# Joining the shared expert to projection and dispatch, and cutting the routed rows of a mixture-of-experts layer into 39 tiles of 128

**Profiler page.** How to read it: one execution, slowest core, us unless ns; L and a number is a source line. 1 busy time by engine, 2 the same in 40 slices (tenths; PEclk the granted TensorE clock), 3 DMA queues, 4 the chain that set the end, 5 groups by cost and what they waited for, 6 DMA issues and landing times. The chain is left out here.

```text
span 3877.4 us, 64555 instructions
## 1 busy us (share of the span) xinstructions
PE 3141.0 (81%) x17124; PEld 2463.7 (64%) x17154; DVE 2730.1 (70%) x4971; ACT 2179.1 (56%) x4442; POOL 1590.7 (41%) x1820
## 2 busy tenths in 40 slices
PE   6678994339999940199999978999999999899677
PEld 4456662339999930177777866777777777687543
DVE  6589995635555559666662408999999999834287
ACT  3378881126666622265665427888888888622243
POOL 4300000132121256465564407666666666442165
PEclk9899996569999975599999999999999999999888
DMA  6675553366666645446466332222222222186200
GB/s 199 213 168 150 150 123 112 123 224 203 225 207 221 205 147 173 152 125 177 141 187 199 108 122 84 80 81 81 81 81 81 80 74 79 41 283 209 72 19 25
DMA packets 425248, 533.49 MB, mean 138 GB/s; under 512 B 40644, under 2 KB 256084, under 8 KB 425140
## 3 DMA queue, kind: packets, MB, share of 16 engines
q1 hardware_dynamic: 413188, 481.60, 40.7%
q0 software_dynamic: 11952, 50.62, 3.7%
HBM read 343.69 MB, written 188.44 MB: 137 GB/s over the span
## 5 line engine op out<-in xcount | busy, mean ns | idle before, releaser
L2294 POOL TENSOR_SCALAR h_probs<-h_exp,h_rowsum_inv 128x512 f32<-128x512 f32 x512 | 354.7, 693 | 373.2 <-DVE h_rowsum_inv L2241 302.8
L2200 ACT ACTIVATE h_exp<-h_scores,h_neg_max 128x512 f32<-128x512 f32 x512 | 352.7, 689 | 200.9 <-DVE h_neg_max L2234 200.8
L2158 PE MATMUL h_pT<-ident,h_probs 128*128 128x128 f32 x2048 | 321.8, 280 | 51.3 <-POOL h_probs L2294 39.9
L2234 DVE TENSOR_REDUCE h_neg_max<-h_scores 128x1 f32<-128x512 f32 x512 | 341.2, 666 | 26.6 <-PE h_scores L2150 25.9
L2158 PEld LDWEIGHTS h_pT<-ident,h_probs 128*128 128x128 f32 x2048 | 229.4, 140 | 198.6 <-POOL h_probs L2294 148.2
L2281 POOL TENSOR_TENSOR h_lo<-h_raw,h_hi 128x512 fp32r<-128x512 f32 x256 | 329.6, 1288 | 63.0 <-ACT h_hi L2189 63.0
L2247 DVE TENSOR_TENSOR h_probsT_lo<-h_pT,h_probsT_hi 128x512 fp32r<-128x512 f32 x512 | 345.1, 674 | 0.0
L1873 PE MATMUL g_pQ<-g_w_hi,g_x 128*128 (+1 forms) x640 | 273.0, 427 | 85.0 <-POOL g_w_lo L2004 84.1
L1449 POOL TENSOR_TENSOR e_h_lo<-e_h,e_h_hi 112x256 fp32r<-112x256 f32 x124 | 110.7, 893 | 467.6 <-ACT e_h_hi L1376 467.6
L2209 ACT CAST h_probsT_hi<-h_pT 128x512 fp32r<-128x512 f32 x512 | 297.5, 581 | 0.6 <-PE h_pT L2158 0.6
L1327 PE MATMUL e_pH<-e_xT_hi,e_w_hi 128*112 128x256 f32 x992 | 280.6, 283 | 15.4 <-DVE e_xT_lo L1436 15.4
(11 more groups left out here) (332 smaller groups left out, 9579.8 us busy)
## 6 DMA issues: line engine op xcount, KB each, us to landing
e_w_raw<-in_w SPq DMA_DIRECT2D x31, 1792.0 KB, 7.6
lnT<-g_out SPq DMA_DIRECT2D x192, 256.0 KB, 2.3
h_raw<-lnT SPq DMA_DIRECT2D x64, 512.0 KB, 5.0
e_w_raw<-in_w SPq DMA_DIRECT2D x31, 896.0 KB, 9.8
b_q_stack<-qk SPq DMA_DIRECT2D x64, 256.0 KB, 7.4
b_k_stack<-qk SPq DMA_DIRECT2D x64, 256.0 KB, 8.7
xq<-f_out SPq DMA_DIRECT2D x16, 1024.0 KB, 5.4
g_w_raw<-in_w_qkv SPq DMA_DIRECT2D x16, 1024.0 KB, 6.2
```

Of the source, the lines that this page charges most:

```text
L2158: last = nc.tensor.transpose(pT[r % 4][:, k], Pn[:, r % 4, bass.ts(k, P)], g["ident"][:])
L2200: nc.scalar.activation(Pr[:, r % 4], pS[r % 2][:], ACT.Exp, bias=nmax[:, r % 4:r % 4 + 1], accum_out=rsum[:, r % 4:r % 4 + 1]).then_inc(ex ...
L2234: v.tensor_reduce(nmax[:, r % 4:r % 4 + 1], pS[r % 2][:], axis=AX, op=ALU.max, negate=True).then_inc(nmax_done.sem, 1)
L2294: nc.gpsimd.tensor_scalar(Pn[:, r % 4], Pr[:, r % 4], rinv[:, r % 4:r % 4 + 1], 1.0, ALU.mult, ALU.mult).then_inc(norm_done.sem, 1)
```

**Old kernel.**

| | us |
|---|---|
| time, median of 3 runs | 3879.06 (3876.19 to 3883.51) |
| the profiled execution: its time / its span | 3879.17 / 3877.4 |
| last product of the stage ahead (attention of layer 0) begins about | 588 |
| `l0_output`: first VectorE row | 604.73 |
| `l0_dispatch`: first load issued | 746.35 |
| `l0_experts`: first load issued | 819.83 |
| `l0_experts`: first weight split on ScalarE | 833.62 |
| `combine_norm`: gathers and VectorE work, from about | 1400 |
| TensorE busy over the span / granted clock of the core | 81% / 0.911 |

**Reference program.**

```python
# output of layer 0 attention, then a gated residual and a layer norm (rows h)
out = _qdq(o) @ _qdq(wp).T + bp
...
scores = jax.nn.softmax((xf @ gate_w).astype(jnp.float32), axis=-1)
_, sel = jax.lax.top_k(scores + expert_bias[None, :], TOPK)
top_scores = jnp.take_along_axis(scores, sel, axis=1)
...
routed_in = xf[token_idx] * top_scores_sorted[:, None]
h = jax.nn.silu(jax.lax.ragged_dot(routed_in, w1, counts)) * jax.lax.ragged_dot(routed_in, w3, counts)
routed_out = jax.lax.ragged_dot(h, w2, counts)
out = jax.nn.silu(xf @ sw1) * (xf @ sw3) @ sw2
out = out.at[token_idx].add(routed_out)
```

**Modification.**

`l0_output` and `l0_dispatch` become one stage. x1 stays on the chip for all 16 tiles, and logits and normed rows no longer go through memory. The shared expert runs in this stage: its weights are loaded and split once, and its 16 tiles of 128 rows are interleaved, units 0 to 5 with the projection in every other step, units 6 to 9 around the routing arithmetic, the rest beside the scatters. Its result is added to x1 there, so `combine_norm` no longer loads or adds it. In the quantisation one VectorE step per tile goes, and the layer norm's last step moves to ScalarE.

`l0_experts` takes routed rows alone: 39 tiles of 128 in 24 slots, 15 pairs (two tiles share one load and split of weights) and 9 singles, mixed evenly. The rows are stationary now and the weights move, 448 columns at a time; the hidden values are transposed on TensorE. Loops become straight code.

```diff
-PT = 256
-ET = (TOPK * T + E0 * (PT - 1)) // PT
-ST = T // PT
-ROWS = (ET + ST) * PT
+CH0 = 4
+PAIRS, SINGLES = 15, 9
+SLOTS0 = PAIRS + SINGLES
+ROWS = (2 * PAIRS + SINGLES) * P
...
 def l0_output(nc, g, t):
+    RB = 9
+    FILL = 20
+    PH2 = 9
+    def unit_at(s):
+        if s >= FILL:
+            return s - FILL + 8
+        return (s - 5) // 2 if s >= 5 and s % 2 else None
...
+            def weights_lo(k):
+                pool.wait_ge(a_hi, k + 1)
+                nc.gpsimd.tensor_tensor(Al[:, k], Ar[:, k % 2], Ah[:, k], ALU.subtract).then_inc(a_lo, 1)
...
+            def shared_out(j):
+                dve.wait_ge(s_mm, j + 1)
...
+                v.scalar_tensor_tensor(out=XS[:, j % 2], in0=pS[:], scalar=g["tanh_gates"][:, 2:3], in1=X1[:, j],
+                                       op0=ALU.mult, op1=ALU.add).then_inc(xs_done, 1)
...
+            for s in range(FILL):
+                if s < NT:
+                    quant(s)
+                if 0 <= s - 1 < NT:
+                    residual(s - 1)
+                if 0 <= s - 3 < NT:
+                    h_lo(s - 3)
+                u = unit_at(s - 1)
+                if u is not None:
+                    unit(u)
+            probabilities()
+            middle(7)
...
+            for s in range(FILL + 10):
+                if 0 <= s - 1 < NT:
+                    project(s - 1)
+                if 0 <= s - 3 < NT:
+                    h_transpose(s - 3)
+                if 0 <= s - 4 < NT:
+                    route(s - 4)
+                u = unit_at(s)
+                if u == PH2:
+                    pe.wait_ge(cst, 7)
+                    pe.wait_ge(mask_s, 1)
...
+                if u is not None and u < NT:
+                    gate_up(u)
+                if u is not None and 0 <= u - 1 < NT:
+                    mid_transpose(u - 1)
+                if u is not None and 0 <= u - 2 < NT:
+                    shared(u - 2)
+                if s < NT:
+                    o_transpose(s)
...
-def l0_dispatch(nc, g, t):
...
 def l0_experts(nc, g, t):
+    kinds = sorted([((2 * k + 1) / (2 * PAIRS), k, 2) for k in range(PAIRS)]
+                   + [((2 * k + 1) / (2 * SINGLES), PAIRS + k, 1) for k in range(SINGLES)])
...
-            def hidden(i, r):
...
-                    for half in range(2):
-                        cols = slice(half * HID + c * HC, half * HID + (c + 1) * HC)
-                        for k in range(KT):
-                            for w, x in ((Ah, Xh), (Ah, Xl), (Al, Xh)):
-                                last = nc.tensor.matmul(pH[c % 2][:, half], w[:, r, k, cols], x[:, r, k],
...
+            def gate_up(j):
+                s = TILES[j][0]
+                pe.wait_ge(x_lo, j + 1)
+                if j == FIRST[s]:
+                    pe.wait_ge(a_lo, KT * (s + 1))
+                if j >= 2:
+                    pe.wait_ge(mid_done, j - 1)
+                for bank, c0, sem in ((pG, 0, gate_mm), (pU, HID, up_mm)):
                     for k in range(KT):
+                        for x, w in ((Xh, Ah), (Xh, Al), (Xl, Ah)):
+                            last = nc.tensor.matmul(bank[j % 2][:, 0:HID], x[:, j % 2, k], w[:, s % 2, k, c0:c0 + HID],
...
 combine_norm:
-            sp.dma_start(Ys[:, r], t["y"][bass.ds(n * P + ET * PT, P), :]).then_inc(in_s[r], 16)
...
-            link(v.tensor_tensor(s2[:], s1[:], Ys[:, r], ALU.add))
```

More of the change, by code:

```diff
@@ L924, in l0_output @@
[L924 to L975, removed]
@@ L999, in _ @@
[L999 to L1039, removed]
@@ L1123, in l0_dispatch @@
-        l_in, h_in, cst, link_s = m.sem("l_in"), m.sem("h_in"), m.sem("cst"), m.sem("link")
-        mx_s, ex_s, mask_s, pre_s, idx_s = m.sem("mx"), m.sem("ex"), m.sem("mask"), m.sem("pre"), m.sem("idx")
-        out_s, r_s, sc_s = m.sem("out"), m.sem("routed"), [m.sem(f"scattered{j}") for j in range(4)]
+        jt = m.sb("slot_row", [P, SLOTS0, 2 * E0])
+        jc = m.sb("jc", [P, SLOTS0, 2 * E0])
+        je = m.sb("je", [P, SLOTS0])
+        expert = m.sb("expert", [P, SLOTS0])
+        expert_i = m.sb("expert_i", [P, SLOTS0], I32)
@@ L1126, in l0_dispatch @@
+        gate_mm, up_mm, silu_done, mid_done, mtr_done, mh_done, ml_done, s_mm, xs_done = (
+            m.sem(s) for s in ("gate_mm", "up_mm", "silu", "mid", "mtr", "mh", "ml", "s_mm", "xs"))
+        xs_stored = [m.sem("xs_stored0"), m.sem("xs_stored1")]
+        cst, mx_s, ex_s, mask_s, pre_s, idx_s, out_s, r_s = (
+            m.sem(s) for s in ("cst", "mx", "ex", "mask", "pre", "idx", "out", "routed"))
+        sc_s = [m.sem(f"scattered{j}") for j in range(4)]
         block = m.block()
+        w13 = t["w13"][E0 * D:(E0 + 1) * D, :].rearrange("(k p) c -> p k c", p=P)
@@ L1193, in _, with probabilities @@
-            link(v.tensor_tensor(Sb[:], Sc[:], eb[:].unsqueeze(1).to_broadcast([P, NT, E0]), ALU.add))
-            dve.wait_ge(cst, 6)
-            for n in range(NT):
+            def probabilities():
+                dve.wait_ge(l_done, NT)
+                dve.wait_ge(eb_in, 16)
+                link(v.tensor_reduce(mx[:], L[:], axis=AX, op=ALU.max))
+                v.tensor_tensor(Es[:], L[:], over(mx[:]), ALU.subtract).then_inc(mx_s, 1)
+                dve.wait_ge(ex_s, 1)
+                link(v.tensor_reduce(sm[:], Es[:], axis=AX, op=ALU.add))
+                link(v.reciprocal(rs[:], sm[:]))
+                link(v.tensor_tensor(Sc[:], Es[:], over(rs[:]), ALU.mult))
+                link(v.tensor_tensor(Sb[:], Sc[:], eb[:].unsqueeze(1).to_broadcast([P, NT, E0]), ALU.add))
@@ L1199, in _ @@
                 v.tensor_tensor(C1[:, n], vi, vj, ALU.is_gt)
-                last = v.tensor_tensor(C2[:, n], vi, vj, ALU.is_equal)
-            link(last)
-            link(v.tensor_tensor(C2[:], C2[:], before[:], ALU.mult))
-            link(v.tensor_tensor(C1[:], C1[:], C2[:], ALU.add))
-            link(v.tensor_reduce(rank[:], C1[:], axis=AX, op=ALU.add))
-            v.tensor_scalar(mask[:], rank[:], float(TOPK), None, ALU.is_lt).then_inc(mask_s, 1)
-            for c in range(TOPK):
-                last = v.tensor_scalar(pick[:, c], rank[:], float(c), None, ALU.is_equal)
@@ L1217, in _ @@
-            link(v.tensor_scalar(tiles[:], c2[:], ROUND, None, ALU.subtract))
-            link(v.tensor_copy(upto[:, 0:1], tiles[:, 0:1]))
-            for e in range(1, E0):
-                link(v.tensor_tensor(upto[:, e:e + 1], upto[:, e - 1:e], tiles[:, e:e + 1], ALU.add))
-            link(v.tensor_tensor(start[:], upto[:], tiles[:], ALU.subtract))
-            link(v.tensor_scalar(start[:], start[:], float(PT), None, ALU.mult))
-            link(v.tensor_tensor(slot[:], pre[:], base[:, 0:NT], ALU.add))
@@ L1224, in _ @@
-            link(v.tensor_tensor(slot[:], slot[:], start[:].unsqueeze(1).to_broadcast([P, NT, E0]), ALU.add))
-            for c in range(TOPK):
-                v.tensor_tensor(sel[:, c], pick[:, c], slot[:], ALU.mult)
-                last = v.tensor_tensor(sel[:, TOPK + c], pick[:, c], Sc[:], ALU.mult)
-            link(last)
-            link(v.tensor_reduce(res[:], sel[:], axis=AX, op=ALU.add))
-            link(v.tensor_tensor(jc[:], upto[:].unsqueeze(1).to_broadcast([P, ET, E0]), jt[:], ALU.is_le))
@@ L1232, in _, with ranks @@
-            link(v.tensor_reduce(je[:], jc[:], axis=AX, op=ALU.add))
-            v.memset(expert[:, ET:], float(E0))
-            link(v.tensor_scalar(expert[:, 0:ET], je[:], E0 - 1.0, None, ALU.min))
-            v.tensor_copy(expert_i[:], expert[:])
-            v.tensor_copy(idx[:], res[:, 0:TOPK]).then_inc(idx_s, 1)
-            dve.wait_ge(h_in, 16)
-            for n in range(NT * TOPK):
+                return v.tensor_tensor(C2[:, n], vi, vj, ALU.is_equal)
+            def ranks():
+                dve.wait_ge(cst, 7)
+                link(v.tensor_tensor(C2[:], C2[:], before[:], ALU.mult))
+                link(v.tensor_tensor(C1[:], C1[:], C2[:], ALU.add))
+                link(v.tensor_reduce(rank[:], C1[:], axis=AX, op=ALU.add))
+                v.tensor_scalar(mask[:], rank[:], float(TOPK), None, ALU.is_lt).then_inc(mask_s, 1)
+                for c in range(TOPK):
+                    v.tensor_scalar(pick[:, c], rank[:], float(c), None, ALU.is_equal)
@@ new lines, in _ @@
+            probabilities()
+            middle(7)
+            mid_lo(6)
+            for n in range(NT):
+                last = compare(n)
+            link(last)
+            shared_out(5)
+            ranks()
+            middle(8)
+            mid_lo(7)
+            shared_out(6)
+            counts()
+            middle(9)
+            mid_lo(8)
+            shared_out(7)
+            places()
+            n = 0
+            for u in range(10, NT + 3):
+                for _ in range(5):
+                    if n < NT * TOPK:
+                        scaled_rows(n)
+                        n += 1
+                if u < NT:
+                    middle(u)
+                if 0 <= u - 1 < NT:
+                    mid_lo(u - 1)
```

(211 more changed lines are left out.)

699 lines of the change are left out of this document (401 added, 298 removed).

**Effect.** The edit saved 5.7% of the run time.

The changed kernel takes 3655.98 us (median of 4, 3655.41 to 3659.59) beside 3878.11 us for the kernel before in the same runs: 222 us less, ratio 0.9427 (95% interval 0.9411 to 0.9443). The profiled execution took 3659.59 us, its span is 3657.8 us.

The account below looks back on a forecast made before the run. Stage lengths add, with TensorE bounding the expert stage and VectorE the combine stage: 3879 - 202 (experts) + 30 (joint stage) - 20 (combine) = about 3687, plus 8 for queueing loads: 3695 us, range 3650 to 3755.

Parts of the forecast that it names:

- the two large ones: Stage terms: expert stage minus 202 us (375 instead of 577), joint stage plus 30 us (262 replacing 232).
- a surcharge of 8 us: On top of the summed time: 8 us for weight loads queueing behind the short tiles.
- the third term: Combine stage: its shared add, 22.3 us of VectorE time, goes; minus 20 us, partly contention that may return.
- half idle: Projection and dispatch before, 588 to 820 us: TensorE half idle at a clock of 0.61, VectorE with gaps behind loads.
- five pieces: Joint stage: first five steps and load 50 us, eleven steps 7.5 each, two tiles 18, routing 40, last tiles and drain 70.
- the first three pieces: Joint stage before routing: first five steps and load 50 us, eleven steps about 7.5 each, two more tiles 18.
- The last piece: End of the joint stage: the last seven shared tiles and the drain take 70 us.
- The price of a tile: Expert stage: about 8.5 us per 128-row tile, from 24 products of 448 columns, 12 of 512 and eight transposes.
- The 15 us for nine singles: Expert stage: 15 us added because VectorE splits an expert in about 7.7 us while TensorE asks again within 8.5.
- Start and drain: Expert stage: time at its start and end besides the tiles, expected to stay near 28 us.
- A slower kernel: Whole kernel: the outcome that the change makes it slower, chance 0.03.

**Why the prediction was right, and which of its terms were mis-sized.**

The prediction was 3695 us, 184 below the time before; the kernel gave 222. The way in which each stage moved was right, and the time, 3656 us, lies in the range (3650 to 3755), 6 us inside its fast end. All three stage terms were mis-sized: the two large ones erred by 21 us each to the same side, and a surcharge of 8 us was not needed. That the time still lies in the range is in part luck: the third term erred by 11 us to the other side, and had it been as forecast, the kernel would have come out near 3645.

**The main cause.** By stages nearly all of the gain is the expert stage: 580.2 us before, 356.6 after. TensorE alone sets its pace, at 17.72 us for 256 rows before and 8.6 us for 128 after, so the stage's length is the number of tiles times a price that the new form of the products hardly changed. Two things took tiles away. The shared expert left: 8 tiles of 256, 142 us at the price before. And rounding each expert's rows up to 128 instead of 256 took 23 tiles of 256 to 39 of 128: with the changed kernel's rows rounded to 256 again (46 tiles of 128) the stage took 417.2 us, 60.6 more. What is left of the 223.6 is about 21 us. Some 9 of them are a shorter start and drain: the first product began 15.2 us after the stage did and not 23.3, and the stage ended 4.6 us behind its last product and not 5.3. The other 12 are the new form of the tile: from first product to last, 31 tiles of 256 took 551.6 us, 8.9 for each 128 rows, and 39 of 128 took 336.8, 8.6 each.

By what was changed the gain is spread wider, since two effects nearly cancel in the joint stage: moving the shared expert brought 142 us in one stage and cost 65 in the other, 77 in all; the finer rounding brought 61; joining projection and dispatch, 57 (below); tile form, start and drain, 21; the combine stage, 9. Unrounded that is 224 us, and the stages ahead and behind took 4 back in the profiled execution.

**Where the shared expert's work went.** The prediction put it into time in which TensorE was half idle, at a price below the 136 us of TensorE work. There was more room than that: half idle was read from 30 us of the projection, and over all of the two stages (588 to 820 us) TensorE was busy for 74 of 232 us. The shared expert did go into that time: with the shared expert left out of the joint stage the stage took 172.8 us instead of 237.9, so its 16 tiles cost 65 us there; run as eight more pairs in the expert stage the same tiles cost 139. The move hides more than half of their work behind VectorE's chains and the scatters. The joint stage could take it in and still be only 8.5 us longer than the two stages before (229.4), because without the shared expert the joined stage is 57 us shorter than they were: x1, logits and normed rows stay on the chip, and one VectorE step per tile is gone. VectorE's waits fell too: in the projection of the kernel before it waited 23.6 us for input rows (14.1 of them at the start) and 20.4 us for a GpSimd step of the layer norm, and in the joined stage 12.2 us for a weight at the start, 0.2 for input rows and nothing for that step. Those 57 us are the difference of two measured stages; which of its parts brings how much was not tried.

**Mis-sized: the joint stage, plus 30 forecast, plus 8.5 measured.** The prediction built it from five pieces (which add up to 260 and not to the 262 that it gives). Four were about right: the first shared tile's Silu came 51 us after the stage's start at 588 (50 forecast), two steps with one shared tile took 14.7 us (15; see the rows below), the routing chain began 146 us into the stage (150 by the first three pieces), and from its first maximum at 733.9 us to the first scatter at 773.5 it took 39.6 (40). The last piece was wrong: 70 us for the last seven tiles and the drain, where 54 passed from the first scatter to the stage's end at 827. Shared tiles also ran during the routing chain (ScalarE's Silu of the ninth, tenth and eleventh starts at 746.9, 756.7 and 764.7), so only five were left behind it, at 8.0 us each. The chain and the tiles were added where they run side by side. ScalarE's rows of the fourth to the sixth shared tile, two steps apart:

```profile
677.25 0.55 ACT L1158 ACTIVATE c_silu<-c_pG 128x448 f32<-128x448 f32 x1 [1.50 <-PE c_pG L1439]
...
691.91 0.55 ACT L1158 ACTIVATE c_silu<-c_pG 128x448 f32<-128x448 f32 x1 [1.50 <-PE c_pG L1439]
...
706.57 0.55 ACT L1158 ACTIVATE c_silu<-c_pG 128x448 f32<-128x448 f32 x1 [1.51 <-PE c_pG L1439]
```

**Mis-sized: the expert stage, minus 202 forecast, minus 223.6 measured.** The price of a tile was right (8.5 forecast; 8.6 measured on the mean, 8.5 where TensorE has no gap). Its products are 7.6 us of that (24 at 0.20 and 12 at 0.23); the eight transposes, for which the prediction gives no price of their own, are the other 0.9. The 15 us for nine singles were not needed: TensorE is busy for all of the stretch from 860 to 1150 us. A pair gives VectorE 17 us for the split that a single asks for in 8.6, and with the two kinds mixed the buffer of one slot ahead can even that out. The allowance becomes real when singles stand in a row: with the nine in front the stage took 11.6 us longer, with one tile every 9.3 us at a DMA share of 1.03. Start and drain took 20 us and not 28, and the stage before was 580 us long and not the 577 that the prediction set out from. The 8 us on top for loads that queue were not needed either, for the same reason as the 15.

**Mis-sized: the combine stage, minus 20 forecast, minus 8.7 measured.** The prediction took an addition's busy time, 22.3 us for 16, for its price and allowed for little of it to come back. An addition alone takes 0.69 us, 16 of them 11 us; the other 11 us of the 22.3 were additions that stood still beside a GpSimd operation (median 693 ns, the longest 4420). In the changed kernel the operation next to it stands still instead. The chain of additions behind the gathers has eight such long operations in the kernel before, eight in the changed kernel, and eight again with an addition put back (3.2 to 4.5 us each); only the operation that they fall on changes. GpSimd's long operation and VectorE's addition side by side in its timeline:

```profile
1254.85 4.05 POOL L1780 TENSOR_TENSOR f_out<-f_clipped,f_magic 128x2048 f32<-128x2048 bf16 x1 [1.30 <-DVE f_clipped L1779]
1255.39 4.05 DVE L1955 TENSOR_TENSOR f_s<-f_routed 128x512 f32<-128x512 f32 x1 [0.62 <-DMA f_x<-x]
1259.48 0.75 DVE L1957 SCALAR_TENSOR_TENSOR f_x<-f_s,tanh_gates,f_x 128x512 f32<-128x512 f32 x1
```

The addition starts half a microsecond into the GpSimd operation and ends half a microsecond behind it, 4.05 us instead of 0.69. The other long ones end the same way, whether they start 0.05 us into the GpSimd operation or 1.41: all eight in the kernel before and all eight in the changed kernel end 0.54 to 0.56 us behind it. With one addition per tile put back and nothing else the stage grew by 8.4 us.

**A slower kernel,** to which the prediction gave 0.03, did not come. TensorE is busy for all of 860 to 1150 us and its granted clock is 1.00 there; it is 0.50 where TensorE is busy for 4.17 of 50 us.

**What to carry to other kernels.**

Where one stage is bound by an engine that idles in the stage next to it, move whole tiles of its work there and price the move by both stages: here the same 16 tiles cost 139 us in one and 65 in the other. In a stage whose length is a tile count times a price, the rounding of ragged groups is work like any other; halving the tile took 61 us away, and its dearer slots cost nothing as long as they were mixed among cheap ones. Take an operation's own duration for the most that its removal brings, and not a mean that has waiting for another engine in it (0.69 us against 1.39 here; 8.7 us were saved with 16 of them, 0.54 each).

**What the runs showed of the hardware.**

An edit in one stage can cost time in a loop four stages later through nothing but where that loop lies in an engine's instruction stream. With the shared expert left out, VectorE's stream was 95 instructions shorter ahead of layer 1's attention, whose loop then had 14 waits of 2.6 us, one every 68.4 us, in which VectorE waited for nothing that the profile shows; one instruction queue moved 139 packets over the span instead of 71, five in each turn of the loop, and the stage took 1115 us instead of 1076. With 95 one-column memsets put in, it took 1076.6 us and the queue moved 71 packets. It is the place that counts and not a shorter stream: with the shared tiles run in the expert stage the built program has 33 VectorE instructions more ahead of that loop than the changed kernel, and the stage took 1115 us there too. Compared by its whole time alone, the kernel without the shared expert would have given it a cost of 16 us; the stages' marks gave 65. The operation that waited is the first of the loop's body, and the loop runs 15 turns, so VectorE goes back to it 14 times, once for each wait. Straight code cost nothing of the kind here: in the expert stage, written out without a loop, TensorE has no gap over the 1499 products from 860 to 1150 us.

DMA moved 336 GB/s over 31 us of singles in a row, more than the 309 that any stretch looked at in the kernel before had.
